# Putting together the row of dst that holds each bound on TensorE instead of gathering it

## The chip, the cores and the metric

The kernel runs on one core of a Trainium2 chip. The metric is the device time of one execution in microseconds (us); the median of several executions counts. The core has five engines that matter here: TensorE (PE, matrix products), VectorE (DVE), ScalarE (ACT), GpSimd (POOL, which also builds the indirect DMAs) and SyncE (SP, which issues the ordinary DMAs).

## The reference

One layer of a graph network with a residual and a normalisation, on 6250 nodes of 512 features and 100000 edges whose `dst` is sorted:

```python
def reference(x, src, dst, W1, b1, W2, b2, eps):
    msgs = x[src]                                            # 100000 x 512
    neigh = jax.ops.segment_sum(msgs, dst, num_segments=6250)
    rst = (1.0 + eps[0]) * x + neigh
    h = jnp.maximum(rst @ W1 + b1, 0.0)                      # 512 -> 1024
    h = h @ W2 + b2                                          # 1024 -> 512
    return layernorm(x + (h + x), axis=-1)
```

## The kernel before

**Tiles.** The nodes are cut into 50 tiles of 125. Each tile has a window of 16 x 128 edges; POOL fetches the rows `x[src]` of a window by 16 indirect DMAs of 128 rows each (`gather`, L465), into one of two rooms of `raw` (`raw[:, i, k, :]`, i is the parity of the tile). TensorE sums them by destination with one-hot matrices (L1197), turns the result (L1138) and runs both layers (L1162, L1178). POOL may gather tile T once its indices are there (`s_idx`), which DVE copies out of what TensorE transposed from the window (`window_T`, L1076, called in the middle of the sums of tile T-2), and once the sums of tile T-2 have freed the room.

**The head.** Before the loop the kernel has to find the windows. There are 200 bounds: the first edge of each quarter of each tile. `dst` is read as 625 rows of 160 edges: row r sits in partition r mod 125, block r div 125 of `dsti` (125 partitions x 5 blocks), together with the first element of the next row.

- SP issues in this order: the first window (L314), 36 edges a partition for an estimate (L316), `dst` in four loads (L318: 4 blocks x 125 rows of 161 elements; L321: the fifth block, 124 rows; L325, L326: the last row), `src` in rows of 160 (L327), then, after DVE has computed where the second window starts (L741), the second window in two small loads (L340), two pieces of W1 (L330) and `eps` (L345). SP then waits for the pairs of src and dst that DVE has put side by side, writes them to DRAM (L349, L351), waits for the gathered rows of dst (`s_rowdst`) and loads a third piece of W1. Then it waits for the written pairs (`s_pad`) and for the flag before it reads the window of tile 2 from the pairs.
- DVE compares the last element of each row with the 200 bounds (`below`, L746); TensorE counts the rows below each bound by 10 matmuls (L1093); DVE makes the row number out of it (`rowidx`, L753), and two copies (L756, L757).
- POOL gathers the 16 slices of tile 0. After the seventh (`ROWS_AFTER`) it waits for `rowidx` and gathers for each bound, in two halves of 100, its row of dst out of DRAM (`rowdst`, L476).
- DVE goes on, in order: `window_tables(1, 1)` (L694, L695), which waits for the second window to be loaded, copied by ACT (L609) and turned by TensorE; the pairs (L765); one-hots; the check that dst is sorted (`falls`, L769 to L771); the low halves of two pieces of W1 (`cut_weights`, L690); then it waits for `rowdst`, counts in it the elements below each bound (L777, L779) and adds 160 x row (L780). That is `PREP_BOUNDARY`. TensorE turns the bounds into one partition (L1101), DVE computes the starts of the windows, the flag (L824) and, over TensorE once more, the edges shared between tiles (`edge_shared`, L849).
- POOL waits for `s_idx` 2, `PREP_BOUNDARY` and `s_pairs`, gathers half of tile 1 (8 slices), then waits for `s_pad` and `edge_shared` and does 4 gathers of pairs (L491), then the other half, 4 gathers of shared rows (L513), tile 2 and so on without a break. The first instruction of the sums on TensorE waits for `s_go`, which DVE gives once the flag and `edge_shared` are done.

All of POOL's work is in program order, as is that of each other engine.

Of the kernel before, what the change touches and what calls it, by code (L numbers as in the profile page):

```python
# [7 lines left out]
I32 = mybir.dt.int32  # L8
ALU = mybir.AluOpType
# [6 lines left out]
D = 512  # L16
# [12 lines left out]
ROW = 160  # L29
RP = 125  # L30
BLK = E // (ROW * RP)
# [21 lines left out]
BHALF = BOUNDS // 2  # L53
# [29 lines left out]
          (6, "x", 2), (7, "x", 3))  # L83
ROWS_AFTER = 7
EARLY = 36
PAIRS_AFTER = 2

PREP_BELOW = 2
PREP_ROWIDX = PREP_BELOW + 1
PREP_TABLES = PREP_ROWIDX + 2  # L90
PREP_BOUNDARY = PREP_TABLES + 3 + 4
# [4 lines left out]
def build(nc, x, src, dst, W1, b1, W2, b2, eps, out):  # L96
# [4 lines left out]
    with ExitStack() as ctx:  # L101
# [6 lines left out]
        def sem(name):  # L108
            return ctx.enter_context(nc.semaphore(name))
# [27 lines left out]
        all_ones = sb("all_ones", [P, P], F32)  # L137
# [31 lines left out]
        other = before[:, SLOTS * D:2 * SLOTS * D]  # L169
        below = other[:, 7 * D:7 * D + BLK * BOUNDS].rearrange("p (b n) -> p b n", b=BLK)  # L170
        rowcmp = other[:, 11 * D:11 * D + 2 * ROW].rearrange("p (h j) -> p h j", h=2)
        bound_node = other[:, 12 * D:12 * D + BOUNDS]
# [41 lines left out]
        s_prep = sem("s_prep")  # L214
        s_prep_pe = sem("s_prep_pe")
        s_rowdst = sem("s_rowdst")
        s_start0 = sem("s_start0")
# [94 lines left out]
        def _(sp):  # L312
# [4 lines left out]
            with nc.allow_non_contiguous_dma(reason="rows of dst, each with the first element of the next"):  # L317
                sp.dma_start(dsti[:, 0:BLK - 1, :],  # L318
                             bass.AP(dst.tensor, dst.offset, [[ROW, RP], [ROW * RP, BLK - 1], [1, ROW + 1]])
                             ).then_inc(s_dst, 16)  # L320
                sp.dma_start(dsti[0:RP - 1, BLK - 1, :],  # L321
                             bass.AP(dst.tensor, dst.offset + (BLK - 1) * ROW * RP, [[ROW, RP - 1], [1, ROW + 1]])
                             ).then_inc(s_dst, 16)
                last_row = dst[E - ROW:E].rearrange("(a j) -> a j", a=1)
                sp.dma_start(dsti[RP - 1:RP, BLK - 1, 0:ROW], last_row).then_inc(s_dst, 16)  # L325
                sp.dma_start(dsti[RP - 1:RP, BLK - 1, ROW:ROW + 1], last_row[:, ROW - 1:ROW]).then_inc(s_dst, 16)  # L326
            sp.dma_start(srci, src.rearrange("(b q j) -> q b j", b=BLK, q=RP)).then_inc(s_src, 16)  # L327
            def load_weights(q):
# [19 lines left out]
            for (c0, c1, _), room in zip(parts, both):  # L348
# [3 lines left out]
                         beyond[:, :, :].rearrange("k p s -> k (p s)")).then_inc(s_pad, 16)  # L352
            sp.wait_ge(s_rowdst, 32)
            load_weights(2)
# [97 lines left out]
        def _(pool):  # L452
# [16 lines left out]
            pool.wait_ge(s_idx, 1)  # L469
            done = 0  # L470
            for b in range(NB):
                for k in BATCHES[b]:
                    if done == ROWS_AFTER:
                        pool.wait_ge(s_prep, PREP_ROWIDX)
                        for h in range(2):
                            pool.indirect_dma_start(  # L476
                                out=rowdst[0:BHALF, h, :], out_offset=None, in_=dst.rearrange("(r j) -> r j", j=ROW),
                                in_offset=bass.IndirectOffsetOnAxis(ap=rowidx[0:BHALF, h:h + 1], axis=0)
                                ).then_inc(s_rowdst, 16)
                    gather(x, 0, k, 0, s_gather[0][b])  # L480
                    done += 1

# [186 lines left out]
        def _(dve):  # L669
            count = [0]  # L670

            def link(ins):
                count[0] += 1
                ins.then_inc(s_prep, 1)
                dve.wait_ge(s_prep, count[0])
# [54 lines left out]
            for t in range(2):  # L730
# [16 lines left out]
                                   lastf[0:RP, :].unsqueeze(2).to_broadcast(shape), ALU.is_gt))  # L747
            assert count[0] == PREP_BELOW
            dve.wait_ge(s_place, 1)
            for q in range(2):  # L750
                one_hot(0, 0, q, s_onehot)
            dve.wait_ge(s_prep_pe, 1)
            link(dve.tensor_scalar(rowidx[0:BHALF, :], tables[0:BHALF, 302:304], float(BLK * RP - 1), None,  # L753
                                   ALU.min))
            assert count[0] == PREP_ROWIDX
            link(dve.tensor_copy(boundary[0:BHALF, 0:2], rowidx[0:BHALF, :]))  # L756
            link(dve.tensor_copy(boundary[0:BHALF, 2:4], tables[0:BHALF, 300:302]))  # L757
# [14 lines left out]

            for q in range(2):
                cut_weights(q)
            dve.wait_ge(s_rowdst, 32)
            for h in range(2):
                link(dve.tensor_scalar(rowcmp[0:BHALF, h, :], rowdst[0:BHALF, h, :], boundary[0:BHALF, 2 + h:3 + h],  # L777
                                       None, ALU.is_lt))
# [4 lines left out]
            assert count[0] == PREP_BOUNDARY  # L783
            dve.wait_ge(s_prep_pe, 2)
            dve.wait_ge(s_const, 1)
# [282 lines left out]
        def _(pe):  # L1068
# [22 lines left out]
            for h in range(2):  # L1091
                for b in range(BLK):
                    mm = pe.matmul(tables[0:BHALF, 302 + h:303 + h], below[0:RP, b, h * BHALF:(h + 1) * BHALF],  # L1093
                                   ones[0:RP, :], start=(b == 0), stop=(b == BLK - 1))
            mm.then_inc(s_prep_pe, 1)
            pe.wait_ge(s_prep, PREP_TABLES)
            window_T(1, True)
# [237 lines left out]
```

## Time and profile before

| | |
|---|---|
| median of 3 executions | 1062.55 us |
| lowest and highest | 1057.8 and 1066.46 us |
| the profiled execution, its time | 1060.32 us |
| its span, first to last instruction | 1058.6 us |
| mean granted TensorE clock | 0.992 |

Busy time and the span in 40 equal slices (digits are tenths of a slice, 9 is 90% or more; a slice is 26.5 us):

```profile
PE 984.2 (93%) x5564; PEld 567.5 (54%) x5564; DVE 435.4 (41%) x1041; ACT 170.9 (16%) x312; POOL 782.1 (74%) x819
PE   1469999999999999999999999999999999999997
PEld 1116565555555555555555555555565555555555
DVE  4533434334334344344334334334333433433433
ACT  1112111111111111111111111111111111111111
POOL 7777777777777777777777777777777777777770
PEclk9979999999999999999999999999999999999999
DMA  6897777877877778777777877877877777777771
```

A busy share is an average: POOL shows 7 tenths in every slice although, as the rows further down show, it has no pause longer than the issue of the next gather. A time of a row is the start in us from the first instruction of the span, then the duration; what stands in brackets is the idle time of the engine before it, and what ended it.

### The profile page before, as it was taken

Reading aid. Unit: us, or ns where it says so; the run is one execution under the profiler, and the core shown is the slowest. Engines: PE = TensorE matmul, PEld = TensorE weight load, DVE = VectorE, ACT = ScalarE, POOL = GpSimd, SP = SyncE. Lnnn points to the kernel's source line nnn. Section 1 sums busy time; section 2 is a strip of 40 time slices with the busy share of each in tenths; the row PEclk is TensorE's granted clock in tenths of the full one; section 3 lists DMA queues with packets and bytes.
Section 4 is the critical chain, followed back from the end, with each engine's and each line's share of the span. In section 5 each row is a group of like instructions: output and inputs, shape, how many; then the busy total and the mean of one; then the engine's idle time right before and its main releaser. Section 6 shows DMA issues by size and latency. Waiting matters only on the chain.

```text
span 1058.6 us, 16399 instructions
## 1 busy us (share of the span) xinstructions
PE 984.2 (93%) x5564; PEld 567.5 (54%) x5564; DVE 435.4 (41%) x1041; ACT 170.9 (16%) x312; POOL 782.1 (74%) x819
## 2 busy tenths in 40 slices
PE   1469999999999999999999999999999999999997
PEld 1116565555555555555555555555565555555555
DVE  4533434334334344344334334334333433433433
ACT  1112111111111111111111111111111111111111
POOL 7777777777777777777777777777777777777770
PEclk9979999999999999999999999999999999999999
DMA  6897777877877778777777877877877777777771
GB/s 206 284 296 229 233 236 229 244 233 230 247 227 229 244 225 237 237 226 231 237 228 231 246 230 223 247 230 229 244 234 228 239 237 229 236 242 228 229 228 38
DMA packets 86011, 244.41 MB, mean 231 GB/s; under 512 B 17300, under 2 KB 20341, under 8 KB 85984
## 3 DMA queue, kind: packets, MB, share of 16 engines
q0 software_dynamic: 64544, 210.95, 67.3%
q1 hardware_dynamic: 21310, 32.97, 9.5%
q8 instruction: 17, 0.28, 0.1%
q10 hardware_dynamic: 130, 0.13, 0.0%
q14 instruction: 10, 0.08, 0.0%
HBM read 230.37 MB, written 13.62 MB: 230 GB/s over the span
## 4 chain that ended last, share of the span: by engine, by line
POOL 60%; issue 21%; PE 15%; DMA 2%; DVE 1%; POOLq 1%; ACT 0%; SPq 0%; DVEq 0%
POOL raw L465 59%; PE hp L1162 5%; PE y L1178 4%; PE acc L1197 4%; DMA win<-in_dst_dram 1%; DMA raw<-in_x_dram,idx 1%; PE turned L1148 0%; POOL shared L513 0%; POOL pair_shared L491 0%; PE turned L1138 0%; PE hturned L1148 0%; PE y L1301 0%; PE hp L1301 0%; POOLq L289 0%; PE tables L1076 0%
## 5 line engine op out<-in xcount | busy, mean ns | idle before, releaser
L465 POOL DMA_INDIRECT raw<-in_x_dram,idx x800 | 770.1, 963 | 245.7 <-issue 240.2
L1197 PE MATMUL acc<-raw,onehot 128*32 128x512 f32 x2200 | 303.2, 611 | 34.8 <-DMA raw<-in_x_dram,idx 32.3
L1178 PE MATMUL y<-w_hi,hT_hi 128*125 128x512 f32 x392 | 163.3, 417 | 0.0
L1162 PE MATMUL hp<-w_hi,rstT_lo 128*125 128x512 f32 x400 | 163.1, 408 | 0.0
L1162 PE MATMUL hp<-w_hi,rstT_hi 128*125 128x512 f32 x400 | 162.5, 406 | 0.0
L1178 PE MATMUL y<-w_lo,hT_hi 128*125 128x512 f32 x392 | 158.4, 404 | 0.0
L1162 PE MATMUL hp<-w_lo,rstT_hi 128*125 128x512 f32 x400 | 157.5, 394 | 0.0
L1178 PE MATMUL y<-w_hi,hT_lo 128*125 128x512 f32 x392 | 155.4, 396 | 0.0
L928 DVE TENSOR_TENSOR late<-hp,b1b 125x512 f32<-125x512 f32 x100 | 69.2, 692 | 180.6 <-PE hp L1162 180.6
L1197 PEld LDWEIGHTS acc<-raw,onehot 128*32 128x32 f32 x2200 | 57.4, 109 | 135.1 <-issue 87.7
L1162 PEld LDWEIGHTS hp<-w_hi,rstT_hi 128*125 128x125 f32 x400 | 74.1, 185 | 57.9 <-issue 41.1
L1178 PEld LDWEIGHTS y<-w_hi,hT_hi 128*125 128x125 f32 x392 | 72.6, 185 | 58.8 <-issue 40.2
L1197 PE MATMUL acc<-shared,onehot_shared 128*32 128x512 f32 x200 | 102.5, 615 | 0.0
L912 DVE SCALAR_TENSOR_TENSOR rst<-xt,onepe,acc 125x512 f32<-125x512 f32 x50 | 37.4, 747 | 133.2 <-PE acc L1197 133.2
L1162 PEld LDWEIGHTS hp<-w_lo,rstT_hi 128*125 128x125 f32 x400 | 74.1, 185 | 16.1
L1162 PEld LDWEIGHTS hp<-w_hi,rstT_lo 128*125 128x125 f32 x400 | 74.3, 186 | 15.5
L1178 PEld LDWEIGHTS y<-w_hi,hT_lo 128*125 128x125 f32 x392 | 72.9, 186 | 16.0
L588 ACT ACTIVATE hT_hi<-hturned 128x500 fp32r<-128x500 f32 x50 | 29.4, 587 | 320.3 <-PE hturned L1148 320.3
L1178 PEld LDWEIGHTS y<-w_lo,hT_hi 128*125 128x125 f32 x392 | 73.0, 186 | 11.9
L582 ACT ACTIVATE rstT_hi<-turned 128x500 fp32r<-128x500 f32 x50 | 29.5, 589 | 256.6 <-PE turned L1138 256.6
L917 DVE TENSOR_TENSOR rstT_lo<-turned,rstT_hi 128x500 fp32r<-128x500 f32 x50 | 33.9, 679 | 80.1 <-ACT rstT_hi L582 80.1
L701 DVE TENSOR_TENSOR onehot<-iota_row,place 128x160 f32<-128x160 f32 x204 | 56.0, 335 | 0.1
(134 smaller groups left out, 630.1 us busy)
## 6 DMA issues: line engine op xcount, KB each, us to landing
raw<-in_x_dram,idx POOLq DMA_INDIRECT x800
xt<-in_x_dram SPq DMA_DIRECT2D x50, 224.0 KB
out_dram<-late SPq DMA_DIRECT2D x49, 224.0 KB
late<-in_L_gnn_W_dram SPq DMA_DIRECT2D x7, 512.0 KB, 7.6
xt<-in_x_dram SPq DMA_DIRECT2D x50, 26.0 KB
out_dram<-late SPq DMA_DIRECT2D x49, 26.0 KB
win<-pairs SPq DMA_DIRECT2D x51, 16.0 KB, 3.4
rst<-in_L_gnn_W_dram SPq DMA_DIRECT2D x1, 512.0 KB, 13.9
```

What stands on the lines that cost most here:

```text
L465: pool.indirect_dma_start(out=raw[:, i, k, :], out_offset=None, in_=table[:, :], in_offset=bass.IndirectOffsetOnAxis(ap=idx[:, slot, k:k + ...
L582: act.activation(rstT[0][:, :, :], turned[:, :, 0:TN], ACT.Copy).then_inc(s_rhi, 1)
L588: act.activation(hT[0][:, n * TC:(n + 1) * TC, :], turned_of_half[n][:, :, 0:TN], ACT.Relu).then_inc(s_hhi, 1)
L701: dve.tensor_tensor(onehot[:, i, AT[q]:AT[q] + n, :], iota_row[:, q * QN:(q + 1) * QN].unsqueeze(1).to_broadcast(shape), place[:, slot, FI ...
L912: dve.scalar_tensor_tensor(out=rst[0:TN, i, :], in0=xt[0:TN, slot, :], scalar=onepe[0:TN, 1:2], in1=acc[i][0:TN, :], op0=ALU.mult, op1=ALU ...
L917: dve.tensor_tensor(rstT[1][:, :, :], turned[:, :, 0:TN], rstT[0][:, :, :].bitcast(F32), ALU.subtract).then_inc(s_rlo, 1)
L928: dve.tensor_tensor(hb[0:TN, cols], hp[n][0:TN, :], b1b[0:TN, cols], ALU.add).then_inc(s_hb, 1)
L1162: mm = pe.matmul(hp[n][0:TN, :], rstT[b][:, c, :], w1[a][:, c, n * D:(n + 1) * D], start=(c == 0 and a + b == 0), stop=(c == TC - 1 and a ...
L1178: mm = pe.matmul(y[0:TN, :], hT[a][:, j, :], w2[b][:, j, :], start=(j == 0 and a + b == 0), stop=(j == HC - 1 and a == 1))
L1197: return pe.matmul(acc[i][q * QN:(q + 1) * QN, :], hot, rows, start=((q, k) == of_q[0]), stop=((q, k) == of_q[-1]))
```

## The change

The row of dst in which a bound falls is no longer fetched from DRAM. With `below[p, b, n]` = 1 where row (b, p) ends below bound n, the wanted row is the first row of dst plus the sum, over all rows below the bound, of the step from that row to the next. So:

- SP loads a second copy of dst, shifted by one row (`dst_next`), in three loads between `dst` and `src`.
- DVE waits for it right after `below`, and computes `row_step = dst_next - dst` (125 x 800) and `first_row` (1 x 160), before the first one-hots and the tables.
- TensorE, after the counts, adds up `first_row` and the five blocks of `row_step` under `below` into PSUM (`acc`), 6 fp32 matmuls of 160 columns for each half of the bounds: 12 in all.
- The two gathers L476 and POOL's wait for `rowidx` after its seventh gather go; `rowidx` becomes a direct write to `boundary`, one DVE copy less.
- DVE compares out of PSUM, and does this, up to `PREP_BOUNDARY`, ahead of the two `cut_weights` instead of after them.
- SP loads the third piece of W1 after `PREP_BOUNDARY` instead of after `s_rowdst`.

```diff
--- before.py
+++ after.py
@@ -81,13 +81,12 @@
 
 BESIDE = ((1, "w", 4), (1, "x", 0), (3, "w", 5), (4, "x", 1), (4, "w", 6), (5, "w", 7),
           (6, "x", 2), (7, "x", 3))
-ROWS_AFTER = 7
 EARLY = 36
 PAIRS_AFTER = 2
 
 PREP_BELOW = 2
-PREP_ROWIDX = PREP_BELOW + 1
-PREP_TABLES = PREP_ROWIDX + 2
+PREP_STEPS = PREP_BELOW + 2
+PREP_TABLES = PREP_STEPS + 2
 PREP_BOUNDARY = PREP_TABLES + 3 + 4
 CONSTS = 10
 SHARED_ROWS = 9
@@ -168,6 +167,9 @@
 
         other = before[:, SLOTS * D:2 * SLOTS * D]
         below = other[:, 7 * D:7 * D + BLK * BOUNDS].rearrange("p (b n) -> p b n", b=BLK)
+        dst_next = other[0:RP, 14 * D:14 * D + BLK * ROW].bitcast(I32).rearrange("p (b j) -> p b j", b=BLK)
+        row_step = other[0:RP, D:D + BLK * ROW].rearrange("p (b j) -> p b j", b=BLK)
+        first_row = other[0:1, 0:ROW]
         rowcmp = other[:, 11 * D:11 * D + 2 * ROW].rearrange("p (h j) -> p h j", h=2)
         bound_node = other[:, 12 * D:12 * D + BOUNDS]
         rowdst = other[:, 13 * D:13 * D + 2 * ROW].bitcast(I32).rearrange("p (h j) -> p h j", h=2)
@@ -213,7 +215,7 @@
         s_pad = sem("s_pad")
         s_prep = sem("s_prep")
         s_prep_pe = sem("s_prep_pe")
-        s_rowdst = sem("s_rowdst")
+        s_dst_next = sem("s_dst_next")
         s_start0 = sem("s_start0")
         s_bound = sem("s_bound")
         s_start = sem("s_start")
@@ -324,6 +326,14 @@
                 last_row = dst[E - ROW:E].rearrange("(a j) -> a j", a=1)
                 sp.dma_start(dsti[RP - 1:RP, BLK - 1, 0:ROW], last_row).then_inc(s_dst, 16)
                 sp.dma_start(dsti[RP - 1:RP, BLK - 1, ROW:ROW + 1], last_row[:, ROW - 1:ROW]).then_inc(s_dst, 16)
+            with nc.allow_non_contiguous_dma(reason="the row of dst behind each row"):
+                sp.dma_start(dst_next[:, 0:BLK - 1, :],
+                             bass.AP(dst.tensor, dst.offset + ROW, [[ROW, RP], [ROW * RP, BLK - 1], [1, ROW]])
+                             ).then_inc(s_dst_next, 16)
+                sp.dma_start(dst_next[0:RP - 1, BLK - 1, :],
+                             bass.AP(dst.tensor, dst.offset + (BLK - 1) * ROW * RP + ROW, [[ROW, RP - 1], [1, ROW]])
+                             ).then_inc(s_dst_next, 16)
+                sp.dma_start(dst_next[RP - 1:RP, BLK - 1, :], last_row).then_inc(s_dst_next, 16)
             sp.dma_start(srci, src.rearrange("(b q j) -> q b j", b=BLK, q=RP)).then_inc(s_src, 16)
             def load_weights(q):
                 if q < TC:
@@ -350,7 +360,7 @@
             sp.wait_ge(s_beyond, 2)
             sp.dma_start(pairs[E:E + WIN, :].rearrange("(k p) s -> k (p s)", p=P),
                          beyond[:, :, :].rearrange("k p s -> k (p s)")).then_inc(s_pad, 16)
-            sp.wait_ge(s_rowdst, 32)
+            sp.wait_ge(s_prep, PREP_BOUNDARY)
             load_weights(2)
 
             def in_two(move, tile_rows, room, signal):
@@ -467,18 +477,9 @@
                     in_offset=bass.IndirectOffsetOnAxis(ap=idx[:, slot, k:k + 1], axis=0)).then_inc(signal, 16)
 
             pool.wait_ge(s_idx, 1)
-            done = 0
             for b in range(NB):
                 for k in BATCHES[b]:
-                    if done == ROWS_AFTER:
-                        pool.wait_ge(s_prep, PREP_ROWIDX)
-                        for h in range(2):
-                            pool.indirect_dma_start(
-                                out=rowdst[0:BHALF, h, :], out_offset=None, in_=dst.rearrange("(r j) -> r j", j=ROW),
-                                in_offset=bass.IndirectOffsetOnAxis(ap=rowidx[0:BHALF, h:h + 1], axis=0)
-                                ).then_inc(s_rowdst, 16)
                     gather(x, 0, k, 0, s_gather[0][b])
-                    done += 1
 
             pool.wait_ge(s_idx, 2)
             pool.wait_ge(s_prep, PREP_BOUNDARY)
@@ -746,14 +747,16 @@
             link(dve.tensor_tensor(below[0:RP, :, :], bound_node[0:RP, :].unsqueeze(1).to_broadcast(shape),
                                    lastf[0:RP, :].unsqueeze(2).to_broadcast(shape), ALU.is_gt))
             assert count[0] == PREP_BELOW
+            dve.wait_ge(s_dst_next, 48)
+            link(dve.tensor_tensor(row_step, dst_next, dsti[:, :, 0:ROW], ALU.subtract))
+            link(dve.tensor_copy(first_row, dsti[0:1, 0, 0:ROW]))
+            assert count[0] == PREP_STEPS
             dve.wait_ge(s_place, 1)
             for q in range(2):
                 one_hot(0, 0, q, s_onehot)
             dve.wait_ge(s_prep_pe, 1)
-            link(dve.tensor_scalar(rowidx[0:BHALF, :], tables[0:BHALF, 302:304], float(BLK * RP - 1), None,
+            link(dve.tensor_scalar(boundary[0:BHALF, 0:2], tables[0:BHALF, 302:304], float(BLK * RP - 1), None,
                                    ALU.min))
-            assert count[0] == PREP_ROWIDX
-            link(dve.tensor_copy(boundary[0:BHALF, 0:2], rowidx[0:BHALF, :]))
             link(dve.tensor_copy(boundary[0:BHALF, 2:4], tables[0:BHALF, 300:302]))
             assert count[0] == PREP_TABLES
             window_tables(1, 1)
@@ -770,18 +773,18 @@
             link(dve.tensor_reduce(verdict[0:RP, 0:1], falls, AX.X, ALU.max))
             link(dve.tensor_scalar(verdict[0:RP, 1:2], verdict[0:RP, 0:1], 0.0, None, ALU.is_gt))
 
-            for q in range(2):
-                cut_weights(q)
-            dve.wait_ge(s_rowdst, 32)
+            dve.wait_ge(s_prep_pe, 2)
             for h in range(2):
-                link(dve.tensor_scalar(rowcmp[0:BHALF, h, :], rowdst[0:BHALF, h, :], boundary[0:BHALF, 2 + h:3 + h],
+                link(dve.tensor_scalar(rowcmp[0:BHALF, h, :], acc[h][0:BHALF, 0:ROW], boundary[0:BHALF, 2 + h:3 + h],
                                        None, ALU.is_lt))
             link(dve.tensor_reduce(boundary[0:BHALF, 4:6], rowcmp[0:BHALF, :, :], AX.X, ALU.add))
             link(dve.scalar_tensor_tensor(out=boundary[0:BHALF, 6:8], in0=boundary[0:BHALF, 0:2],
                                           scalar=float(ROW), in1=boundary[0:BHALF, 4:6],
                                           op0=ALU.mult, op1=ALU.add))
             assert count[0] == PREP_BOUNDARY
-            dve.wait_ge(s_prep_pe, 2)
+            for q in range(2):
+                cut_weights(q)
+            dve.wait_ge(s_prep_pe, 3)
             dve.wait_ge(s_const, 1)
             dve.tensor_copy(boundf[:, 0:BOUNDS], tables[0:1, 0:BOUNDS]).then_inc(s_bound, 1)
             dve.tensor_copy(verdict[0:1, 1:2], tables[0:1, BOUNDS:BOUNDS + 1]).then_inc(s_bound, 1)
@@ -1093,6 +1096,14 @@
                     mm = pe.matmul(tables[0:BHALF, 302 + h:303 + h], below[0:RP, b, h * BHALF:(h + 1) * BHALF],
                                    ones[0:RP, :], start=(b == 0), stop=(b == BLK - 1))
             mm.then_inc(s_prep_pe, 1)
+
+            pe.wait_ge(s_prep, PREP_STEPS)
+            for h in range(2):
+                pe.matmul(acc[h][0:BHALF, 0:ROW], all_ones[0:1, 0:BHALF], first_row, start=True, stop=False)
+                for b in range(BLK):
+                    mm = pe.matmul(acc[h][0:BHALF, 0:ROW], below[0:RP, b, h * BHALF:(h + 1) * BHALF],
+                                   row_step[:, b, :], start=False, stop=(b == BLK - 1))
+            mm.then_inc(s_prep_pe, 1)
             pe.wait_ge(s_prep, PREP_TABLES)
             window_T(1, True)
             pe.wait_ge(s_place, 2)
```

## Rows read from the trace of the kernel before

**Rows 1.** The page's chain that ended last, shares by engine

```profile
POOL 60%; issue 21%; PE 15%; DMA 2%; DVE 1%; POOLq 1%; ACT 0%; SPq 0%; DVEq 0%
```

**Rows 2.** Groups by line: busy us, mean ns, idle us before, releasers

```profile
L465 POOL DMA_INDIRECT raw<-in_x_dram,idx x800 | 770.1, 963 | 245.7 <-issue 240.2 <-DVE idx L694 2.9 <-PE acc L1197 2.6
```

**Rows 3.** Timeline of POOL: head, one later wait, last gather

```profile
12.56 0.95 POOL L465 DMA_INDIRECT raw<-in_x_dram,idx  x1 [0.30 <-issue]
14.23 1.00 POOL L476 DMA_INDIRECT raw<-in_dst_dram,rowidx  x1 [0.72 <-DVE boundary L756]
15.53 1.01 POOL L476 DMA_INDIRECT raw<-in_dst_dram,rowidx  x1 [0.31 <-issue]
16.85 0.96 POOL L465 DMA_INDIRECT raw<-in_x_dram,idx  x1 [0.30 <-issue]
...
28.86 0.94 POOL L465 DMA_INDIRECT raw<-in_x_dram,idx  x1 [0.30 <-issue]
...
39.34 0.95 POOL L491 DMA_INDIRECT pair_shared<-pairs,edge_shared  x1 [0.45 <-issue]
...
122.58 0.94 POOL L465 DMA_INDIRECT raw<-in_x_dram,idx  x1 [0.77 <-PE acc L1197]
...
1031.21 0.94 POOL L465 DMA_INDIRECT raw<-in_x_dram,idx  x1 [0.30 <-issue]
```

**Rows 4.** Chain in order of time: start us, us, what

```profile
8.14 10.46 DMA win<-in_dst_dram
...
64.31 7.37 DMA raw<-in_x_dram,idx
```

**Rows 5.** DMA view, 3 to 7 us: packets, MB, share of 16 engines

```profile
q1 hardware_dynamic: 596, 0.36, 31.6%
```

**Rows 6.** Timeline of SP in the head: issues of the loads

```profile
2.23 0.37 SPq L318 DMA_DIRECT2D xt<-in_dst_dram  x1
...
4.12 0.30 SPq L326 DMA_DIRECT2D xt<-in_dst_dram  x1
4.47 0.27 SPq L327 DMA_DIRECT2D raw<-in_src_dram  x1
7.53 0.49 SPq L340 DMA_DIRECT2D win<-in_src_dram  x1
...
21.35 1.28 SPq L349 DMA_DIRECT2D pairs<-raw  x2
```

**Rows 7.** Timeline of DVE in the head

```profile
8.78 0.17 DVE L744 CAST lastf<-xt 125x5 f32<-125x5 int32 x1 [2.22 <-DMA xt<-in_dst_dram]
...
13.77 0.16 DVE L753 TENSOR_SCALAR rowidx<-tables 100x2 int32<-100x2 f32 x1 [2.96 <-PE tables L1093]
...
21.74 0.98 DVE L769 TENSOR_TENSOR xt<-xt 125x800 f32<-125x800 int32 x1
...
23.78 0.15 DVE L771 TENSOR_SCALAR verdict<-verdict 125x1 f32<-125x1 f32 x1
23.97 2.40 DVE L690 TENSOR_TENSOR w_lo<-late,w_hi 128x1024 fp32r<-128x1024 f32 x2
26.29 0.68 DVE L777 TENSOR_SCALAR raw<-raw,boundary 100x160 f32<-100x160 int32 x2
...
27.52 0.16 DVE L780 SCALAR_TENSOR_TENSOR boundary<-boundary 100x2 f32<-100x2 f32 x1
28.78 0.35 DVE L786 COPY shared<-tables 1x200 f32<-1x200 f32 x1 [1.09 <-PE tables L1103]
...
38.34 0.23 DVE L849 TENSOR_SCALAR edge_shared<-dst_shared,iota_col 128x4 int32<-128x4 f32 x1
```

**Rows 8.** Timeline of PE in the head: the counts and the turned bounds

```profile
10.24 3.49 PE L1093 MATMUL tables<-all_ones,raw 125*100 125x1 f32 x20 [3.54 <-DVE raw L746]
...
27.83 0.82 PE L1101 MATMUL tables<-ident,boundary 100*1 100x100 f32 x4 [8.28 <-DVE boundary L780]
```

**Rows 9.** SP's first line after its wait for written pairs

```profile
L434 SPq TENSOR_LOAD <-flag x1: 448/448/448, 37.2 to 37.2; - x1
```

## The prediction

> **What bounds the kernel now.** I read the page's chain of work that ended last first: POOL and the pauses called issue hold 81% of it [rows 1]. The reader is to see in the groups by line that the 800 gathers of `raw` take 770.1 us and are followed by 245.7 us of idle time, of which 240.2 us is the issue of the next gather: POOL never stops, and a step costs (770.1 + 245.7)/800 = 1.27 us [rows 2]. The last gather starts at 1031.21, 27 us before the end [rows 3]. Before it the timeline of POOL has three pauses above 0.4 us: 0.72 before the gather of dst rows, 0.45 before the pairs, 0.77 at 122.58, where TensorE had not freed a room [rows 3]. So whatever moves a gather of POOL moves the end by as much, as long as POOL's waits stay short. TensorE is close behind: its loop starts on a gather that lands at 64.31 + 7.37 = 71.7 us [rows 4], and after that it held POOL back once, by 0.47 us more than a normal pause (0.77 - 0.30). So it is no cushion for a loss, and it can eat a part of a gain.
>
> The head therefore has to be read as a race: at each place where POOL waits, who comes last?
>
> **What goes.** After the seventh gather (12.56, 0.95 long, 0.30 pause) the eighth could start at 13.81; it starts at 16.85 [rows 3]. Two gathers and the wait for `rowidx` cost POOL 3.04 us. All of it is on the chain. One DVE copy and the read of DRAM rows go too, off the chain.
>
> **What is added on DVE.** `row_step` is the shape of L769 (125 x 800 out of int32): 0.98 us [rows 7]. `first_row` lies between 0.15 us (a tiny instruction, L771) and 0.35 us (L786, one partition, 200 columns) [rows 7]; I take 0.2. The wait for the counts idles DVE for 2.96 us before L753 [rows 7], which would hide these 1.2 us if `dst_next` were there at 10.2 us. The compares out of PSUM I price as L777, 0.68 us for both [rows 7]; the copy L786 out of PSUM took 0.35 for 200 columns, so two of 160 are bounded by 0.34 each on either reading.
>
> **What is added on TensorE.** 12 fp32 matmuls with 100-column weights. Below: L1093, 10 matmuls of one column in 3.49 us, 0.35 each; above: L1101, 2 of 100 columns in 0.82 us, 0.41, stretched by 160/100 to 0.66 [rows 8]. So 4.2 to 7.9 us; I take 0.45 each, 5.4 us, nearer L1101. They are needed only after `falls`. They run behind the counts, while TensorE otherwise idles (8.28 us before L1101, [rows 8]); I show below that the second window comes later than they end.
>
> **What is added on SP's queue.** Three loads, issued between dst and src. The three like them took 1.89 us to issue (2.23 to 4.12) [rows 6], so `src` is issued at 6.36 instead of 4.47 and SP is ready at 6.6, just when the start of the second window arrives: its issue at 7.53 [rows 6] stays within 0.1 us. The price is not the issue but the transfer. From 3 to 7 us queue q1 carries the dst load, and its 596 packets fill 31.6% of 16 engines, that is 5.06 engines [rows 5]: a load of 125 rows works on five of the sixteen, fully busy. A load of 124 rows I put on four. So each of four engines gets 500/5 + 124/4 = 131 new packets of 640 bytes, on the same engines that then serve `src` (625/5 = 125 packets each), and behind `src` the second window. The trace shows that the window already suffers from this: the two small loads are issued at 7.53 and 8.14, and the last lands 10.46 us later, at 18.60 [rows 4]. dst had landed at 8.78 [rows 7]. In the 9.82 us between, the slowest engine did its 125 packets of src and the window's: at most 79 ns a packet. Lower bound, a row with hardly a gather beside it: 31.6% of 16 engines over 4 us is 20.2 us for 596 packets, 34 ns [rows 5]. The new packets run beside the gathers, as src's do, but from 28.86 - 0.30 - 3.04 = 25.5 us on POOL has nothing to gather [rows 3]; I take 73 ns, near the upper row. 131 x 73 ns: **the second window lands 9.5 us later, at 28.1** (4.4 us later at the lower bound, 10.3 at the upper).
>
> The Trainium skill (DMA: Bandwidth & Descriptors, section "Why a DMA increments its semaphore by 16 and not by 1") says that a hardware-queued copy uses the largest number of engines up to 16 that divides the slowest dimension, and takes the lowest-numbered. By it 125 rows go to 5 engines and 124 to 4, each time the same ones, so it speaks against this change; the 5.06 engines of the trace agree. If the new loads were spread over all 16, by the same 73 ns the window would be late by 624/16 x 73 ns = 2.8 us instead of 9.5.
>
> **What the late window moves.** `dst_next` itself is there at about 8.8 + 9.5 = 18.3 us. DVE waits for it with everything behind `below`: the first one-hots, the tables, `window_tables(1, 1)`. Row steps to 19.5, tables by 20.5, TensorE's sums by 25 (at the upper price 27.4): all before 28.1. With the window at 18.60, `falls` ended at 23.93 [rows 7], 5.33 us later; nothing in that stretch changes, so it now ends at 33.43. Then follow directly the compares, the count and L780: 26.29 to 27.68, 1.39 us [rows 7]. `PREP_BOUNDARY` is at 34.8. POOL, which was ready for tile 1 at 28.86 - 3.04 = 25.8 [rows 3], starts it at 35.1: a pause of 9.3 us that was none.
>
> The second race is at the pairs. Before, 4.85 us passed from the end of `falls` to L786 (28.78) [rows 7]. Now it is 1.39 + 2.40 of `cut_weights`, under which TensorE turns the bounds, 3.9 with gaps: 0.95 us are won. `edge_shared` was done at 38.57 [rows 7]; now at 38.57 + 9.5 - 0.95 = 47.1. The 8 gathers of tile 1 took POOL 39.34 - 28.86 = 10.48 us with what follows [rows 3], so it could start the pairs at 45.6; it waits another 1.85 us, and starts the pairs 0.35 us after `edge_shared`, at 47.45, where it started them at 39.34 [rows 3]. The written pairs could be last instead: SP issued them at 21.35 [rows 6], and they were there at 37.2 [rows 9]; 9.5 us later is 46.7, so they bind only if they are half a us slower; I expect them sooner, as POOL pauses. The third piece of W1 is issued at 34.9 instead of 25.3, and `s_go` comes some 8.5 us later; both move with POOL.
>
> **The sum.** -3.04 (gathers and wait gone) + 9.3 (pause before tile 1) + 1.85 (before the pairs) = +8.1 us, the same as 47.45 - 39.34. In general the shift is D - 1.4, D being the lateness of the window. Nothing after it gives time back: POOL runs without pauses. Only the 0.47 us at 122.58 could come back. 1058.6 + 8.1 makes a span of 1066.7; the profiled execution took 1060.32 and the median is 1062.55, 2.2 above; on the median it gives 1070.6, slower by 0.8%.
>
> **The rivals.**
> - *Hidden loads, faster.* The new loads don't delay the window: D near 0. For it: its 512-byte packets are few, and dst_next is issued before the gathers' bulk. Against it: the 10.46 us that it takes now [rows 4]. Even then POOL doesn't keep the 3.04 us: `edge_shared` would be ready at 37.6, so the pairs start at 37.9, and the gain is 1.4 us: 1061.1. It becomes a gain at all only for D under 1.4 us.
> - *Cheap packets.* 34 ns each, D = 4.4, shift +3.0: 1065.6. For it: that is the rate of dst's load [rows 5]. Against it: no gathers ran then.
> - *Dear packets, slower by over 1%.* The written pairs, also rows for 125 partitions, 625 packets on five engines, took from 21.35 to 37.2 [rows 6, 9]: 127 ns a packet at most, beside gathers and W1. At 118 ns D = 15.5 and the shift is +14.1: 1076.7. From D = 12.0, 92 ns a packet, it is over 1%. 
> - *TensorE relatively later.* The last gather before TensorE's loop takes 7.37 us to land [rows 4]. If it grows by 1 or 2 us, TensorE holds POOL back by that, as it did at 122.58 us [rows 3]: 1071.6 to 1072.6.
>
> **How the numbers follow.** My forecast, with the last rival in it, 0.62; cheap packets 0.14; dear packets 0.14; hidden loads 0.10. The range goes from the hidden loads, 1061, to the dear packets, 1077, both on its edges. About 1% is what a measurement of this kernel can tell from no change. Slower by over 1% (over 1073.2): the dear packets and the upper end of mine, 0.20; faster by over 1% needs more than the 3.04 us that go at all, only noise of the runs, 0.02; within 1% 0.78.
>
> **What would show it.** In the profile after: the last small load of the second window lands near 28 us; POOL pauses some 9 us before the first gather of tile 1 and about 2 us before the pairs; `row_step` starts near 18 us, not 10; TensorE's 12 matmuls end before L1076 of the second window; the pairs start near 47.5, and the last gather near 1039. If `row_step` starts before 12 us, the DMA step is wrong and the forecast falls to the first rival; if the window is on time and POOL still pauses, the order on DVE or TensorE is what I missed.

## The result, and the profile after

| | before | after |
|---|---|---|
| median of 19 executions each | 1061.46 us | 1067.5 us |
| ratio | | 1.0053, 95% interval 1.0043 to 1.0063 |
| span of the profiled execution | 1058.6 us | 1064.8 us |
| second window converted by ScalarE | 18.63 us | 25.58 us |
| first gather of tile 1 | 28.86 us | 33.20 us |
| first gather of pairs | 39.34 us | 45.30 us |
| last gather | 1031.21 us | 1036.83 us |

By the ratio the change costs 5.6 us, 0.53%; the two medians differ by 6.0. The times of the window and of the gathers are starts. Of the 3 us that GpSimd saves at the two gathers nothing is seen at the end, since GpSimd now waits twice for the chain that begins with the second window.

The second window at ScalarE (ACT), in the kernel before and after the change:

```profile
18.63 0.41 ACT L609 ACTIVATE winf<-win 16x256 f32<-16x256 int32 x1 [15.28 <-DMA win<-in_dst_dram]
```

```profile
25.58 0.41 ACT L610 ACTIVATE winf<-win 16x256 f32<-16x256 int32 x1 [22.23 <-DMA win<-in_dst_dram]
```

The timeline of GpSimd (POOL) after the change, in the head and at its last gather; compare [rows 3]:

```profile
24.13 0.94 POOL L475 DMA_INDIRECT raw<-in_x_dram,idx  x1 [0.30 <-issue]
33.20 1.31 POOL L475 DMA_INDIRECT raw<-in_x_dram,idx  x1 [8.13 <-DVE boundary L781]
...
42.66 0.95 POOL L475 DMA_INDIRECT raw<-in_x_dram,idx  x1 [0.31 <-issue]
45.30 0.95 POOL L492 DMA_INDIRECT pair_shared<-pairs,edge_shared  x1 [1.70 <-DVE edge_shared L852]
...
1036.83 0.94 POOL L475 DMA_INDIRECT raw<-in_x_dram,idx  x1 [0.30 <-issue]
```

The slices of tile 0 are through at 25.1 us instead of 28.6 (28.86 less a pause of 0.30, [rows 3]), then come 8.13 us of pause and, before the pairs, 1.70. Both name their releaser: `PREP_BOUNDARY` (L781) and `edge_shared` (L852).

The second pause decides. The pairs start 0.77 us after `edge_shared` ends, here (44.53 to 45.30) and in the kernel before (38.57 to 39.34, [rows 7] and [rows 3]). So GpSimd was already held at the pairs before the change, by 0.15 us: its pause there was 0.45 and not 0.30. The pairs can come earlier only with `edge_shared`; what GpSimd saves ahead of them comes through only if `edge_shared` comes earlier too.

The timeline of SyncE (SP), which issues the loads; compare [rows 6]. L330, L333, L336 are `dst_next`, L337 is `src`, L350 the second window, L340 W1:

```profile
4.23 0.27 SPq L330 DMA_DIRECT2D raw<-in_dst_dram  x1
4.54 2.86 SPq L333 DMA_DIRECT2D raw<-in_dst_dram  x1
7.45 1.16 SPq L336 DMA_DIRECT2D raw<-in_dst_dram  x1
8.65 0.27 SPq L337 DMA_DIRECT2D raw<-in_src_dram  x1
10.03 6.64 SPq L350 DMA_DIRECT2D win<-in_src_dram  x1
16.78 0.35 SPq L350 DMA_DIRECT2D win<-in_dst_dram  x1
17.18 0.90 SPq L340 DMA_DIRECT2D late<-in_L_gnn_W_dram  x2
```

An issue that took 0.3 to 0.7 us before now takes 2.86 and 6.64: SyncE itself is held up. And from the chain of waits in order of time (start us, us, what), the second part of the window; compare [rows 4]:

```profile
16.78 8.77 DMA win<-in_dst_dram
```

The timeline of VectorE (DVE); compare [rows 7]:

```profile
9.07 0.17 DVE L745 CAST lastf<-xt 125x5 f32<-125x5 int32 x1 [2.49 <-DMA xt<-in_dst_dram]
...
16.67 0.99 DVE L751 TENSOR_TENSOR raw<-raw,xt 125x800 f32<-125x800 int32 x1 [6.19 <-DMA raw<-in_dst_dram]
17.70 0.23 DVE L752 CAST raw<-xt 1x160 f32<-1x160 int32 x1
...
30.73 0.15 DVE L774 TENSOR_SCALAR verdict<-verdict 125x1 f32<-125x1 f32 x1
30.92 0.80 DVE L778 TENSOR_SCALAR raw<-acc,boundary 100x160 f32<-100x160 f32 x2
...
32.28 0.16 DVE L781 SCALAR_TENSOR_TENSOR boundary<-boundary 100x2 f32<-100x2 f32 x1
32.47 2.36 DVE L691 TENSOR_TENSOR w_lo<-late,w_hi 128x1024 fp32r<-128x1024 f32 x2
34.75 0.35 DVE L789 COPY shared<-tables 1x200 f32<-1x200 f32 x1
...
44.30 0.23 DVE L852 TENSOR_SCALAR edge_shared<-dst_shared,iota_col 128x4 int32<-128x4 f32 x1
```

`row_step` (L751) waits 6.19 us for `dst_next`. L774 ends at 30.88, 5.30 us after ScalarE starts on the window, as in the kernel before (23.93 - 18.63). And TensorE's timeline; compare [rows 8]:

```profile
17.98 0.85 PE L1102 MATMUL acc<-raw,all_ones 1*100 1x160 f32 x2 [3.96 <-DVE raw L752]
18.77 2.99 PE L1104 MATMUL acc<-raw 125*100 125x160 f32 x10
21.68 0.85 PE L1102 MATMUL acc<-raw,all_ones 1*100 1x160 f32 x2
22.47 2.99 PE L1104 MATMUL acc<-raw 125*100 125x160 f32 x10
26.14 0.36 PE L1079 MATMUL tables<-ident,winf 16*128 16x16 f32 x2 [0.68 <-ACT winf L610]
```

The 12 sums (24 records, two for each) end at 25.46. The window is converted from 25.58 on, and TensorE idles 0.68 us before the transposes: the sums were under cover, with 0.68 us to spare.

### The profile page after: what moved, and what is told of

The parts are those of the page before. It is cut to its first block, busy times and chain, and to the rows that moved or that the text cites. A ratio compares the mean times of both kernels' runs of the same rounds, so it can differ in the third digit from the quotient of the medians.

```text
span 1064.8 us, 16451 instructions
## 1 busy us (share of the span) xinstructions
PE 992.8 (93%) x5588; PEld 573.8 (54%) x5588; DVE 436.8 (41%) x1042; ACT 170.9 (16%) x312; POOL 780.1 (73%) x817
## 4 chain that ended last, share of the span: by engine, by line
POOL 60%; issue 21%; PE 11%; DMA 3%; DVE 2%; SPq 1%; POOLq 1%; ACT 0%; DVEq 0%
POOL raw L475 60%; PE hp L1173 4%; PE y L1189 3%; PE acc L1208 3%; DMA raw<-in_x_dram,idx 2%; DMA win<-in_dst_dram 1%; SPq L350 1%; POOL pair_shared L492 0%; PE turned L1159 0%; POOL shared L514 0%; PE hturned L1159 0%; PE y L1312 0%; PE hp L1312 0%; SPq L333 0%; POOLq L291 0%
```

## The experiments

Two theories stood against each other. A: the packets that `dst_next` puts on few busy DMA engines make the second window late, and through it `PREP_BOUNDARY` and `edge_shared`. B: the added waits, sums and the new order on VectorE and TensorE do it. The runs below are given with their ratio to the kernel before on the same chip and its 95% interval; the times inside the head come from one profiled execution each.

### Spreading dst_next

```diff
-sp.dma_start(dst_next[:, 0:BLK - 1, :], AP(dst.offset + ROW, [[ROW, RP], ...]))
-sp.dma_start(dst_next[0:RP - 1, BLK - 1, :], ...)
+for r0, r1 in ((0, 112), (112, RP)):
+    sp.dma_start(dst_next[r0:r1, 0:BLK - 1, :], AP(dst.offset + (1 + r0) * ROW, [[ROW, r1 - r0], ...]))
+for r0, r1 in ((0, 112), (112, RP - 1)):
+    sp.dma_start(dst_next[r0:r1, BLK - 1, :], ...)
```

> The changed kernel with each dst_next load split at row 112 (112 rows and the rest), so that its packets are spread over more engines; same bytes, nothing else moved. Theory A (the 131 packets that dst_next puts on each of a few busy engines make the second window late): 28 + 4 + 7 + 1 = 40 packets on an engine instead of 131, at the 53 to 57 ns that the changed kernel shows, make the window land near 21 us instead of 25.56 (before: 18.60); TensorE's 12 sums then start near 14 us and end near 21.7, so the window's transposes follow at once; the pairs start near 41 and the end is 3 to 5 us earlier than in the changed kernel, +0.5 to +2.5 us against the kernel before. Theory B (the sums, row steps and the new order on TensorE and VectorE make the loss): the time stays at that of the changed kernel, +5.6 us.

Measured: 1.0018 (1.0004 to 1.0032), against 1.0053 of the change. The window is converted at 22.09 us, the sums run from 14.49 to 21.9, the pairs start at 41.80. Same bytes, same instructions on all compute engines, and by the two ratios two thirds of the loss are gone: theory B can't say why.

### The loads alone

```diff
 # kernel before
 sp.dma_start(dsti[RP - 1:RP, BLK - 1, ROW:ROW + 1], ...)
+# the three loads of dst_next, as in the change
 sp.dma_start(srci, ...)
 ...
 pool.wait_ge(s_prep, PREP_BOUNDARY)
+pool.wait_ge(s_dst_next, 48)
```

> The kernel before with nothing but the three dst_next loads added between dst and src; their data is used by nobody, GpSimd only has them landed before its first gather of tile 1. Theory A: the window lands near 25.5 us, the bound rows' count at 34.6, edge_shared at 45.5, the pairs start near 45.9 instead of 39.34: +6.5 us in all, more than the change itself, since the two gathers stay. Theory B: less than 1 us.

Measured: 1.0035 (1.0022 to 1.0048), 3.7 us, with none of the new computing in it. Theory A stands, but its size was missed: the window is at 22.97, the pairs start at 43.47, 4.1 us later than in the kernel before [rows 3] where 6.5 were expected. So two thirds of the loss are there with the loads alone, and the rest isn't shown by this run. The lateness is not a constant; what it depends on is taken up below.

### The same number of packets again

```diff
 # the changed kernel
+# the three loads once more, into a room that nobody reads
 sp.dma_start(srci, ...)
 ...
-dve.wait_ge(s_dst_next, 48)
+dve.wait_ge(s_dst_next, 96)
```

> The changed kernel with the three dst_next loads issued twice, the second time into a room nobody reads; VectorE waits for both. Theory A: another 131 packets on each busy engine, at 53 to 61 ns: the window lands another 7 to 8 us later (near 33 to 35), the pairs start 7 to 8 us later than in the changed kernel (near 53), the time is +1.2 to +1.3% of the kernel before. A theory in which only the presence of the load and the wait matters, not its packets, gives +0.55% as in the changed kernel.

Measured: 1.0119 (1.0095 to 1.0144), on the chip of the next two runs. The window is at 33.77. GpSimd's timeline in this run:

```profile
41.77 1.31 POOL L484 DMA_INDIRECT raw<-in_x_dram,idx  x1 [17.42 <-DVE boundary L790]
...
53.85 0.94 POOL L501 DMA_INDIRECT pair_shared<-pairs,edge_shared  x1 [1.72 <-DVE edge_shared L861]
```

With none, one and two sets of loads the pairs start at 39.70, 46.71 and 53.85 us on this chip (the first two from the runs below), so each set costs 7.01 and 7.14 us there; the window is at 18.98, 26.99 and 33.77. Twice the packets, twice the loss: it goes by the packets and not by the presence of a load.

### The size of the lateness, on one chip

The kernels before and after once more, unchanged, beside two variants.

> The kernel before, profiled on the chip of the three runs that follow, since the lateness of the second window came out at 6.96 us between the two first profiles and at about 4.4 us with the loads alone. By theory A the window lands at 18 to 19 us here too; if it lands clearly later or earlier, the price of a packet changes from execution to execution and the lateness has to be taken within one chip.

Measured: one execution of 1057.69 us; window at 18.98, pairs at 39.70.

> The changed kernel, profiled and timed on the same chip as the others of this set. Theory A: window 4 to 7 us later than in the kernel before, pairs start later by that less 1 us, total +3.5 to +5.6 us.

Measured: 1.0055 (1.0036 to 1.0073). The window is at 26.99, 8.01 us later than in the profile of the kernel before on this chip; pairs at 46.71, 7.01 later; the last gather at 1034.16 against 1028.68, 5.48 later. So 1.5 us of what the head lost were not there at the end. From the first gather of pairs to the last gather the profiled executions took 991.87 and 988.98 us before and 991.53 and 987.45 after: they differ among themselves by as much, and this part carries no reading of a us.

### The window ahead of the backlog

```diff
+# the second window's two loads
 # the three loads of dst_next
 sp.dma_start(srci, ...)
-# the second window's two loads
```

> The changed kernel with the second window issued ahead of dst_next and src instead of behind them; same loads, same packets. Theory A, in its narrow form (the window itself is what is late): it lands near 11 us, TensorE's transposes are then held by its own sums until about 25, and src, which lands near 25 as before, holds the pairs on VectorE: falls end about 2 us earlier than in the changed kernel, so 1 to 2 us of the loss come back and no more. If nothing comes back, what is late is not the window but the whole backlog (dst_next, src). If all 5 us come back, the window alone was it.

Measured: 1.0030 (1.0015 to 1.0044). The window is converted at 10.93, as expected, and still the pairs start at 45.29, 1.42 earlier than in the changed kernel on this chip. VectorE's timeline says what is last now:

```profile
24.69 0.87 DVE L768 COPY raw<-xt 125x480 int32<-125x480 int32 x2
27.64 0.65 DVE L768 COPY raw<-raw 125x480 int32<-125x480 int32 x2 [2.08 <-DMA raw<-in_src_dram]
```

It is `src`. What is late is the whole backlog of the busy engines; the window was only the last of the line. Of the 7.01 us at the pairs 5.59 stayed. In time 1.0030 stayed of 1.0055, so nearly half came back, with intervals that overlap; one profile of each doesn't say which of the two is nearer. The run also speaks to the 6.64 us for which SyncE was held at the issue of the window: here the window's loads were issued at 7.64 and 8.09 without delay, and at the pairs most of the loss stayed. SyncE was held at the next load behind the backlog instead, at W1:

```profile
11.03 7.38 SPq L331 DMA_DIRECT2D late<-in_L_gnn_W_dram  x2
```

### dst_next through ScalarE's queue

```diff
-sp.dma_start(dst_next[...])   # three loads, between dst and src
+act.dma_start(dst_next[...])  # the same, after window_f32(0, 0, 0, True)
```

> The changed kernel with the three dst_next loads issued by ScalarE, so on a queue of its own, right after it converted the first window; same packets, same shapes. If what counts is the work of the few engines (theory A), src and the window still land late, near 24 to 27 us, and the time stays within 1.5 us of the changed kernel. If what counts is only the place behind dst_next in SyncE's queue, the window lands near 19 us and 4 us or more of the loss come back.

Measured: 1.0083 (1.0059 to 1.0108), a miss on the time: 3.0 us above the 1.0055 of the changed kernel where 1.5 were allowed. The intervals overlap, but at the pairs the profiles agree with it, 49.29 against 46.71. The window came when theory A said, at 25.23, not at 19: a queue of its own doesn't help. The loads now also slow `dst` (used at 11.51 instead of 9.1) and come later themselves: `row_step` starts at 21.40 instead of 18.23. TensorE's timeline:

```profile
22.71 0.85 PE L1102 MATMUL acc<-raw,all_ones 1*100 1x160 f32 x2 [6.24 <-DVE raw L752]
23.49 2.99 PE L1104 MATMUL acc<-raw 125*100 125x160 f32 x10
26.41 0.85 PE L1102 MATMUL acc<-raw,all_ones 1*100 1x160 f32 x2
27.19 2.99 PE L1104 MATMUL acc<-raw 125*100 125x160 f32 x10
30.11 0.39 PE L1079 MATMUL tables<-ident,winf 16*128 16x16 f32 x2
```

The transposes start at 30.11, 4.88 us behind the start of the window's conversion; in the changed kernel it is 0.56 (25.58 to 26.14). These 4.3 us are the price of the sums once their cover is gone. I had left it out of what I expected of this run.

### The order of the weight cuts

```diff
+for q in range(2):
+    cut_weights(q)
 dve.wait_ge(s_prep_pe, 2)
 # compares, count, PREP_BOUNDARY
-for q in range(2):
-    cut_weights(q)
```

> The changed kernel with the two weight cuts on VectorE put back ahead of the compares, as the kernel before has them. By the prediction's step this takes away about 1 us: PREP_BOUNDARY 2.36 us later, GpSimd's first pause 2.4 us longer, the pause before the pairs 1.4 us shorter, the pairs and the end 1 us later than in the changed kernel.

Measured: 1.0052 (1.0033 to 1.0071), not to be told from the 1.0055 of the change on this chip. Inside the head the step is seen: from the window (26.24) to the pairs (46.89) it is 20.65 us, where both profiles of the changed kernel have 19.72 and the spread dst_next has 19.71. The kernel before, with the old order, has 20.71 and 20.72. So the new order is worth 0.9 us at the pairs; the time doesn't resolve it.

### What makes a packet dear

```diff
 # kernel before
 sp.wait_ge(s_dst, 64)
+sp.wait_ge(s_winf, 2)      # second window converted
 for q in range(2):
     load_weights(q)
```

> The kernel before with SyncE waiting for the second window to be converted before it issues the two pieces of W1. Open question: why 131 new packets cost 53 to 61 ns each where the 125 of src had cost up to 77 to 79. If the traffic of W1, issued at 8.8 us in the kernel before and only at 17 us in the changed one, made src's packets dear, the window lands near 16.3 us here instead of 18.6 to 19.0. If it lands where it did, W1 is not the reason. Time: within 0.2% of the kernel before either way, as GpSimd does not wait there.

Measured: 0.9998 (0.9981 to 1.0014); the window is at 17.90, 0.73 and 1.08 us earlier than in the two profiles of the kernel before, where 2.3 to 2.7 were expected; `dst` was late in this execution. Taken from the use of `dst` to the conversion of the window, over the packets that a busy engine has to do between (125 of src, 131 for each set of dst_next, 40 if spread; the few of the window are left out):

| run | dst used | W1 issued | window | packets | ns each |
|---|---|---|---|---|---|
| before | 8.78 | 8.77 | 18.63 | 125 | 79 |
| before, again | 9.18 | 9.17 | 18.98 | 125 | 78 |
| before, W1 after the window | 9.64 | 18.39 | 17.90 | 125 | 66 |
| after | 9.07 | 17.18 | 25.58 | 256 | 64 |
| after, again | 9.21 | 18.70 | 26.99 | 256 | 69 |
| after, cuts first | 9.32 | 16.80 | 26.24 | 256 | 66 |
| loads alone | 9.52 | 18.32 | 22.97 | 256 | 53 |
| loads twice | 9.51 | 27.70 | 33.77 | 387 | 63 |
| dst_next spread | 9.61 | 13.18 | 22.09 | 165 | 76 |

Packets are dearest, 76 to 79 ns, in the three stretches that lie wholly or mostly beside W1's traffic. In the changed kernel W1 is issued halfway through the stretch, and a packet costs 64 to 69. That points to W1, but it is not the whole account: the run without any of W1 beside the stretch still costs 66, more than the loads alone with some of it. That run also differs in a second way: GpSimd was held 1.98 us for `rowidx` in it, and 0.72 in the kernel before. So what W1 alone is worth isn't separated, from one execution of each. Why the loads alone cost 53 stays open too. There GpSimd was held 1.94 us for `rowidx` and gathered narrower rows in between, but in the run with W1 late it did the same at 66 ns, so this can't be the reason by itself:

```profile
14.97 1.00 POOL L486 DMA_INDIRECT raw<-in_dst_dram,rowidx  x1 [1.94 <-DVE boundary L767]
```

```profile
15.10 1.00 POOL L477 DMA_INDIRECT raw<-in_dst_dram,rowidx  x1 [1.98 <-DVE boundary L757]
```

### Spreading everything

```diff
-sp.dma_start(srci, src.rearrange("(b q j) -> q b j", b=BLK, q=RP))
+for r0, r1 in ((0, 112), (112, RP)):
+    sp.dma_start(srci[r0:r1, :, :], src_rows[r0:r1, :, :])
 # and the same for dst, dst_next and the written pairs
```

> The changed kernel with all loads and stores in rows for 125 partitions split at row 112: dst, dst_next, src and the written pairs. Theory A: dst lands by 7 us, the second window by 12 us. Then TensorE's own order is last: its 12 sums (7.7 us) stand ahead of the window's transposes, which follow near 19 us, falls ends near 24.4, PREP_BOUNDARY near 25.8, edge_shared near 38, pairs near 38.3: 1 us faster than the kernel before. Theory B: still over 3 us slower than the kernel before.

> The kernel before with the same split of dst, src and the written pairs (no dst_next). Control for the last: the window lands near 11 us instead of 18.60, but GpSimd waited for it only 0.42 us through rowidx, so by theory A the time stays or gains at most 0.5 us; should it gain 1 us or more, the contention of the five engines cost the kernel before something that its waits do not show.

Measured: the changed kernel with it 0.9975 (0.9964 to 0.9985), the kernel before with it 0.9997 (0.9986 to 1.0009). Busy DMA from 3 to 7 us in the first of them, in the view of [rows 5]:

```profile
q1 hardware_dynamic: 1179, 0.68, 73.1%
```

596 packets on 31.6% of 16 engines have become 1179 on 73.1%: 11.7 engines' worth instead of 5.06. The window is converted at 12.93. GpSimd, in the changed kernel spread and then in the kernel before spread, at its first gather of pairs:

```profile
36.65 0.94 POOL L500 DMA_INDIRECT pair_shared<-pairs,edge_shared  x1 [0.45 <-issue]
```

```profile
39.77 0.94 POOL L497 DMA_INDIRECT pair_shared<-pairs,edge_shared  x1 [0.30 <-issue]
```

This is the change with its obstacle out of the way: hardly a pause is left in either, and the changed kernel is 3.12 us ahead at the pairs, and 0.22% of the time, 2.3 us. The two gathers and their issues are 2.99 of the 3.12; slower single gathers in the second run add 0.44, and the start of the first gather (4.47 against 4.32) and `edge_shared` take 0.15 each. The first run was expected at 1 us faster and came out at 2.6: the sums, in the way of the transposes, ended at 17.6 and not at 19, and `edge_shared` came at 35.88 and not at 38. It was still the last to come, by 0.15 us:

```profile
35.65 0.23 DVE L860 TENSOR_SCALAR edge_shared<-dst_shared,iota_col 128x4 int32<-128x4 f32 x1
```

```diff
 # the changed kernel, all spread; on TensorE:
+pe.wait_ge(s_prep, PREP_TABLES)
+window_T(1, True)
 pe.wait_ge(s_prep, PREP_STEPS)
 # 12 sums
-pe.wait_ge(s_prep, PREP_TABLES)
-window_T(1, True)
```

> The changed kernel with all 125-row loads and stores split at row 112 (as in the run e3_spread_all), and TensorE's transposes of the second window put ahead of its 12 sums. Theory A says that GpSimd had no pause left in e3_spread_all, so moving the sums out of the window's way gains nothing: PREP_BOUNDARY comes up to 1 us earlier, the pairs start at the same time, ratio 0.997 to 0.998. If it gains 1 us or more, the sums still cost something there.

Measured: 0.9943 (0.9921 to 0.9965). That is lower than expected. The interval reaches to that of the run before it on another chip (0.9964 to 0.9985), and the head shows no cause: the window is at 14.46, `PREP_BOUNDARY` at 24.3 where it was at 23.8, the pairs at 37.16 where they were at 36.65, with the same pause of 0.45 before them. So I don't take the order on TensorE as the reason for the lower time; whether it gains anything is open. Both kernels are faster than the kernel before.

## Why the prediction was right, and where it was off

The forecast was a loss of 8.1 us, 1070.6 us in the range 1061 to 1077. Measured are 1067.5 and a loss of 5.6 to 6.0 us; 1.1 us of the 3.1 between the two times come from the median before, 1061.46 in the result and 1062.55 when the forecast was made. The mechanism held; the price of a packet was too high.

- **The bound.** GpSimd almost without pauses: right. The time followed the start of the pairs in sign and roughly in size. Against the profile of the kernel before on the same chip the shift of the pairs, as a share of the time, lies inside the interval of the ratio for the changed kernel, cuts first, loads twice and ScalarE's queue. It lies outside for three: the window first (0.53% against 0.15 to 0.44), W1 late (0.16 against at most 0.14), and the order on TensorE with all spread (a gain of 0.24 against 0.35 to 0.79).
- **The gain of the two gathers, 3.04 us.** It is there when all loads are spread: 3.12 us at the pairs, close to 3.04 in part by chance, as the parts given above show. But "all of it is on the chain" overlooked that `edge_shared` stood only 0.15 us behind. Without an earlier `edge_shared` none of it can be had; [rows 3] and [rows 7] held this already.
- **The five engines.** Right as a mechanism: spread loads, doubled loads and the loads alone all moved the window the way the packets on a busy engine say. The rule of the Trainium skill (DMA: Bandwidth & Descriptors, section "Why a DMA increments its semaphore by 16 and not by 1") named the way out as well: 112 is a multiple of 16, so 112 rows go to all of them; by the trace, the share went from 31.6 to 73.1%.
- **The price of a packet, 73 ns: this is the step that was off.** I took it from src's stretch in the kernel before, 79 ns, and corrected it only for GpSimd's end. The new packets cost (25.58 - 18.63)/131 = 53 ns, and 61 on the other chip. Src's stretch also lay wholly beside W1's 1 MB; in the changed kernel W1 is issued at 17.18, halfway through. That is the likely reason in part, and not separated from others. The window was late by 6.95 us instead of 9.5: 2.55 us less, where the shift of the pairs was missed by 2.15; the next point is the other 0.4.
- **The pairs, D - 1.4 us.** Measured 45.30 - 39.34 = 5.96 with D = 6.95, so D - 1.0, the 0.95 that I gave to the new order and nothing more. I let GpSimd start 0.35 us after `edge_shared`; it took 0.77 (44.53 to 45.30), as it did in the rows of the kernel before (38.57 to 39.34). So the first rival, D = 0, would have gained 1.0 us and not 1.4.
- **The pauses.** Forecast 9.3 and 1.85 us; measured 8.13 and 1.70, with the 0.30 of an issue in them.
- **SyncE's issues.** "Its issue stays within 0.1 us" was wrong: the window was issued at 10.03 and 16.78 instead of 7.53 and 8.14. With the window first most of the shift of the pairs stayed, so it cost little, but it was missed.
- **The sums.** 5.4 us forecast, 7.5 measured (17.98 to 25.46), inside the bounds of 4.2 to 7.9. The cover that I put until 28.1 ended at 26.14, when the transposes could start; the step came out at nothing with 0.68 us to spare. ScalarE's queue showed its price of 4.3 us.
- **"Nothing after it gives time back."** Not settled: in one pair of profiles 1.5 us came back between the pairs and the last gather, in the other 0.34, and the executions differ there by themselves. GpSimd's pause of 0.77 at 122.58 is gone after the change, but the second profile of the kernel before doesn't have it either.
- **The rivals.** Hidden loads are out: in every run with `dst_next` in full rows of 125 the window was late, or `src` where the window went first. Cheap packets (34 ns) and dear ones (118 ns) bracketed what came; it lay between the cheap ones and mine. TensorE was not later: in the first pair of profiles its loop started on a gather that took 4.73 us to land, not 7.37 [rows 4], in the second on one of 5.44 against 5.09.

## What to carry to other kernels

Ask of a saving what stands right behind it: the two gathers cost 3 us of GpSimd's time, but the chain to `edge_shared` was 0.15 us behind and had to come earlier too. Before a gather is replaced by a load, look at what the load stands in front of on its queue and how many DMA engines it works on: here 400 KB in rows for 125 partitions put a small load that everybody waits for 7 us back, more than twice what the gathers had cost. Cut a partition count that shares no large factor with 16 at a multiple of 16 (112 + 13), as here for all the loads and for the written pairs: the same change then runs 0.25% faster than the kernel before instead of 0.53% slower. With only the new load cut it still lost 0.18%. A price for a packet taken from one stretch holds only beside the same neighbours; check what else is moving data in it.

## What the runs showed of the hardware

- From 3 to 7 us the loads in 125 rows are worth 5.06 engines in [rows 5]; cut into 112 + 13 rows they bring 11.7 (73.1%).
- The issue of a load on SyncE is not always some 0.4 us: behind a backlog on few engines single issues took 2.86 and 6.64 us, 7.41 in the loads alone and 8.11 with the loads twice. On ScalarE's queue the same loads took 2.18 and 2.60 us to issue.
- GpSimd starts the first gather of pairs 0.77 us after `edge_shared`, which it waited for, has ended on VectorE, in both profiles above.
- TensorE's five matmuls of 160 fp32 columns (ten records) took 2.99 us and, as second half in three runs (all spread, window first, loads twice), 1.60, while the profile gives a granted clock of 1.00, the level of 2.4 GHz, for both stretches. In the run with all spread:

```profile
12.31 2.99 PE L1112 MATMUL acc<-raw 125*100 125x160 f32 x10
15.22 0.83 PE L1110 MATMUL acc<-raw,all_ones 1*100 1x160 f32 x2
15.99 1.60 PE L1112 MATMUL acc<-raw 125*100 125x160 f32 x10
```

The first half followed 3.4 us of counting without a break in that run; in six other runs the second half took 2.99 as well. What decides it was not tested.
